# Second layer's attention and coupling network in one block, with the coupling's first half in the attention's drain

## The edit

The two blocks become one. The steps of the last sequence are written out: its scores and context carry the coupling's transposes and its first matrix layer of the first half between them, and its output projection comes between the layers of the coupling's first and second run. For the last sequence alone the reciprocals are not sent through DRAM: eight matmuls with matrices of ones and zeros (`of_pair`, built by eight small copies when the block starts) write them, repeated, into the PSUM tile that the maxima used. The coupling reuses PSUM tiles and SBUF of the attention (`probs`, `values`, the first layer's expert weights). VectorE takes sums, moments and moves in another order, the mean of the twisted input is taken from half the channels, `cur` of the third cycle is formed from a twisted `cur` rather than from a scaled `x3`, and the last root, scaling and move go group by group, some of them on ScalarE and VectorE.

```diff
-def l1_layer(nc, k, rden_d, x1_d, eout_d):
+def second_layer(nc, k, rden_d, x1_d, eout_d, out):
...
@@ @block.sync
-                if real(b - 1):
+                if real(b - 1) and b < B:
                     sp.wait_ge(rden_sb, b)
-                    sp.dma_start(rden_d, rden[:, :]).then_inc(rden_out, 16)
+                    sp.dma_start(rden_d[b % 2], rden[:, :]).then_inc(rden_out, 16)
...
@@ @block.tensor
+            def spread_reciprocals(j):
+                if j == 0:
+                    pe.wait_ge(of_pair_set, QUADS * 2)
+                    pe.wait_ge(rden_sb, B)
+                    pe.wait_ge(x3T_sb, GROUPS)
+                at_least(pe, divided, (B - 1) * QUADS + j - 1)
+                for e in two:
+                    last = pe.matmul(by_query[:, j % 2, e * N:(e + 1) * N], of_pair[:, j, e, :], rden[:, :], start=True, stop=True)
+                last.then_inc(spread_ps, 1)
...
+            def last_step():
+                b = B - 1
+                scores_by_key(b, 2)
+                context(b, 0)
+
+                scores_by_key(b, 3)
+                context(b, 1)
+                denominators(b, 0)
+                turn(0, 0)
...
+                context(b, 6)
+                turn(0, 3)
+
+                context(b, 7)
+                denominators(b, 3)
+
+            def first_run():
+                layer1(0, 1)
+                layer1(0, 2)
+                spread_reciprocals(0)
+                spread_reciprocals(1)
+                layer2(0, 0)
+                layer1(0, 3)
+                spread_reciprocals(2)
+                spread_reciprocals(3)
+                global_layer(0, 0)
+                project(B - 2, 0)
+                global_layer(0, 1)
+                project(B - 2, 1)
+                global_layer(0, 2)
+
+            def second_run():
+                layer2(0, 1)
+                turn(1, 0)
+                turn(1, 1)
+                layer3(0)
+                project(B - 1, 0)
+                project(B - 1, 1)
+                layer1(1, 0)
+                turn(1, 2)
+                layer4(0)
...
+            def run(n):
+                layer2(n - 1, 1)
+                turn(n, 0)
+                if n == HALVES:
+                    global_layer(1, 0)
+                turn(n, 1)
+                layer3(n - 1)
...
@@ @block.vector
+            def last_step():
+                reciprocals(B - 2)
+                add_attention(B - 3)
+                third_input(B - 3)
+                set_up()
+                for g in range(GROUPS):
+                    token_sums(0, g)
+                reciprocals(B - 1)
+                for j in range(QUADS):
+                    divide(B - 2, j)
+
+            def first_runs():
+                for j in range(QUADS):
+                    divide(B - 1, j)
+                add_attention(B - 2)
+                third_input(B - 2)
+                global_part(0)
+                token_sums(1, 0)
+                token_sums(1, 1)
+                add_attention(B - 1)
+                couple(0)
+                third_input(B - 1)
+                move_first(0, 0)
+                move_first(0, 1)
+                token_sums(1, 2)
+                move_first(0, 2)
+                move_first(0, 3)
+                mean_squares()
+                token_sums(1, 3)
+                global_part(1)
+                couple(1)
...
+            last_factors(0, slice(0, GB), 1, 0)
+            last_scale(0)
+            last_move(0, 0)
+            last_factors(0, slice(GB, HB), 2, 2)
+            dve.wait_ge(by_pool, 1)
+            last_move(0, 1)
+            couple(5)
+            variances(1)
...
```

More of the change, by code:

```diff
@@ new lines, in second_layer @@
+        (g1, g2, g3), (gb1, gb2, gb3), spread = k["gc_w"], k["gc_b"], k["spread"]
+        g3_rep = sb("g3_rep", [F3, P], FP32)
+        of_pair = sb("of_pair", [P, QUADS, 2, P], FP32)
+        spread_g, spread_t = sb("spread_g", [P, 1], FP32), sb("spread_t", [P, 1], FP32)
+        x3T = [sb(f"x3T{i}", [P, W], FP32) for i in range(GROUPS)]
+        h1 = [sb(f"h1_{i}", [P, W], FP32) for i in range(GROUPS)]
+        h2 = [sb(f"h2_{i}", [P, W], FP32) for i in two]
+        h3 = sb("h3", [P, W], FP32)
@@ new lines, in second_layer @@
+        both, squares = sb("both", [P, 2, HB], FP32), sb("squares", [P, 2, HB], FP32)
+        moments = sb("moments", [P, 2, ALL], FP32)
+        mean_t, mean_sq = sb("mean_t", [P, ALL], FP32), sb("mean_sq", [P, ALL], FP32)
+        var, rstd = sb("var", [P, HB], FP32), sb("rstd", [P, HB], FP32)
+        factors, shift = sb("factors", [P, 2, ALL], FP32), sb("shift", [P, ALL], FP32)
+        ps_t = [by_query[:, i, :] for i in two]
+        ps_1 = [ps_m[:, :], by_key[:, 0, :]]
+        ps_2 = [by_key[:, 1, :], ps_c[:, :, :].rearrange("p e n -> p (e n)")]
@@ L1075, in _ @@
             steps(step)
+            for g in range(HALVES * GROUPS):
+                sp.wait_ge(normed[g], 1)
+                sp.dma_start(out[g * W:(g + 1) * W, :].rearrange("(j p) c -> p j c", p=P),
+                             result[:, g * GB:(g + 1) * GB, :]).then_inc(stored, 16)
+            sp.wait_ge(stored, 16 * HALVES * GROUPS)
         @block.tensor
@@ new lines, in turn @@
+            def turn(n, g):
+                src, s = (x3 if n < HALVES else cur), n % HALVES
+                if n == 0:
+                    pe.wait_ge(max_done, B * PRE)
+                elif n == 1:
+                    pe.wait_ge(divided, B * QUADS)
+                    pe.wait_ge(x3_step, (B // 2 + 2 * g + 2) * X3)
+                else:
+                    pe.wait_ge(moved, (n - 2) * GROUPS + g + 1)
+                at_least(pe, x3T_sb, n * GROUPS + g - 1)
+                for j in range(GB):
+                    last = pe.transpose(ps_t[g % 2][:, j * P:(j + 1) * P], src[:, s * HB + g * GB + j, :], ident[:, :])
+                last.then_inc(t_ps, 1)
@@ new lines, in layer1, with layer2 @@
+            def layer1(n, g):
+                pe.wait_ge(x3T_sb, n * GROUPS + g + 1)
+                if n == 0 and g == 0:
+                    pe.wait_ge(rows_sb, B * 2)
+                elif n == 0 and g == 1:
+                    pe.wait_ge(p_sb, B * PRE)
+                at_least(pe, h1_sb, n * GROUPS + g - 1)
+                pe.matmul(ps_1[g % 2], w1[:, :], x3T[g][:, :], start=True, stop=True).then_inc(h1_ps, 1)
+            def layer2(n, i):
+                pe.wait_ge(h1_sb, n * GROUPS + 2 * i + 2)
+                if n == 0 and i == 1:
+                    pe.wait_ge(ctx_sb, B * QUADS)
+                at_least(pe, h2_sb, (n - 1) * 2 + i + 1)
+                for u in two:
+                    last = pe.matmul(ps_2[i][u * F2:(u + 1) * F2, :], w2[:, :], h1[2 * i + u][:, :], start=True, stop=True)
+                last.then_inc(h2_ps, 1)
@@ new lines, in layer3, with layer4 @@
+            def layer3(n):
+                pe.wait_ge(h2_sb, n * 2 + 2)
+                if n == 0:
+                    pe.wait_ge(g_sb, G)
+                at_least(pe, tanh_sb, n)
+                for i in two:
+                    last = pe.matmul(ps_3[i * F2:(i + 1) * F2, :], w3[:, :], h2[i][:, :], start=True, stop=True)
+                last.then_inc(h3_ps, 1)
+            def layer4(n):
+                pe.wait_ge(h3_sb, n + 1)
+                for j in range(GB):
+                    last = pe.matmul(ps_z[:, j:HB:GB], h3[:, j * P:(j + 1) * P], w4[:, :], start=True, stop=True)
+                last.then_inc(z_ps, 1)
@@ new lines, in last_step @@
+            def last_step():
[6 more added lines that the diff above has]
+                turn(0, 0)
+                scores_by_key(b, 4)
+                context(b, 2)
+                scores_by_key(b, 5)
+                context(b, 3)
+                denominators(b, 1)
+                turn(0, 1)
+                scores_by_key(b, 6)
+                context(b, 4)
+                layer1(0, 0)
+                scores_by_key(b, 7)
+                context(b, 5)
+                denominators(b, 2)
+                turn(0, 2)
+                context(b, 6)
+                turn(0, 3)
+                context(b, 7)
+                denominators(b, 3)
@@ L1252, in _ @@
+            for b in range(-4, B - 1):
+                step(b)
+            last_step()
+            first_run()
+            second_run()
+            for n in range(HALVES, RUNS):
+                run(n)
+            layer2(RUNS - 1, 1)
+            layer3(RUNS - 1)
+            layer4(RUNS - 1)
         @block.scalar
@@ new lines, in copy_out, with scale_last @@
+            def copy_out(n, g):
+                act.wait_ge(t_ps, n * GROUPS + g + 1)
+                at_least(act, h1_ps, (n - 1) * GROUPS + g + 1)
+                if 0 < n <= HALVES:
+                    act.wait_ge(summed, (n - 1) * GROUPS + g + 1)
+                act.activation(x3T[g][:, :], ps_t[g % 2], ACT.Copy).then_inc(x3T_sb, 1)
+            def scale_last(s, g, blocks):
+                for j in blocks:
+                    t = s * HB + g * GB + j
```

(206 more changed lines are left out.)

512 lines of the change are left out of this document (162 added, 350 removed).

## What the kernel has to compute

```python
q, k, v = x @ Wq, x @ Wk, x @ Wv                       # 16 heads, 8 channels each in q and k, 64 in v
attn = softmax(where(causal, -inf, q @ k.T / sqrt(8)))
x = layernorm(x + (attn @ v) @ Wo)                     # "x3" in the kernel, 4096 tokens x 128

gf = sigmoid(g3(gelu(g2(gelu(g1(x.mean(over tokens)))))))      # one number per sequence
out = x
for _ in range(3):
    tf = sigmoid(w4(gelu(w3(gelu(w2(gelu(w1(out))))))))        # one number per token, 128-128-64-32-1
    coupling = 0.1 + adaptive_range * (0.7 * gf + 0.3 * tf - 0.5) * 2.0
    o_r, o_i, p_r, p_i = split(out, 4)
    out = out + coupling * concatenate([p_r, -p_i, -o_r, o_i])
x = layernorm(x + out)
```

## Baseline

| | |
|---|---|
| time, median of 3 runs | 943.27 us (940.21 to 946.65) |
| the profiled execution | 940.97 us, span 939.2 us |
| busy: PE, DVE, ACT, POOL | 84%, 60%, 49%, 33% |
| last sequence's steps (two, almost empty) | about 804 to 846 us of the span |
| coupling block | about 848 us to the end |

### Profiler output for the unedited kernel

How to read it: one execution, slowest core, us unless ns; L and a number is a source line. 1 busy time by engine, 2 the same in 40 slices (tenths; PEclk the granted TensorE clock), 3 DMA queues, 4 the chain that set the end, 5 groups by cost and what they waited for, 6 DMA issues and landing times. The chain is left out here.

```text
span 939.2 us, 19825 instructions
## 1 busy us (share of the span) xinstructions
PE 787.7 (84%) x7317; PEld 445.9 (47%) x7317; DVE 560.2 (60%) x1572; ACT 464.4 (49%) x734; POOL 311.9 (33%) x460
## 2 busy tenths in 40 slices
PE   1588999998938999359999999999999999848981
PEld 0234444444425778224555555555555555534430
DVE  4558999999541111244667666666667766333584
ACT  0467888877812222025545544444545545305662
POOL 3022333333327000334444434344444332204135
PEclk9989999999958999778999999999999999977996
DMA  1275333333205554121444333334444332220003
GB/s 26 71 236 132 91 94 100 96 94 90 68 28 126 149 146 117 50 76 46 98 97 97 83 85 80 81 72 92 91 96 97 86 86 52 51 51 0 1 1 89
DMA packets 111707, 78.06 MB, mean 83 GB/s; under 512 B 12272, under 2 KB 103088, under 8 KB 111616
## 3 DMA queue, kind: packets, MB, share of 16 engines
q1 hardware_dynamic: 107984, 71.16, 30.5%
q0 software_dynamic: 3344, 5.56, 2.2%
q10 hardware_dynamic: 288, 0.13, 0.1%
HBM read 37.86 MB, written 13.63 MB: 55 GB/s over the span
## 5 line engine op out<-in xcount | busy, mean ns | idle before, releaser
L1383 DVE TENSOR_REDUCE l_neg_max<-l_by_query 128x6 bf16<-128x768 f32 x128 | 122.6, 958 | 130.5 <-PE l_by_query L1129 129.8
L1455 POOL TENSOR_SCALAR_AFFINE_SELECT l_probs<-l_probs 128x512 f32<-128x512 f32 x128 | 89.4, 698 | 186.9 <-ACT l_probs L1258 186.8
L494 ACT ACTIVATE l_probs<-l_ps_s,minus_bound 128x1024 f32<-128x1024 f32 x128 | 137.9, 1116 | 2.9 <-PE l_ps_s L368 1.9
L1258 ACT ACTIVATE l_probs<-l_by_key 128x768 f32<-128x768 f32 x128 | 103.8, 811 | 66.2 <-PE l_by_key L1159 61.9
L1174 PE MATMUL l_ps_c<-l_probs,l_values 128*64 128x256 f32 (+1 forms) x1024 | 113.5, 343 | 0.0
L1198 PE MATMUL l_ps_v<-w_o,l_ctx 128*128 128x128 f32 x512 | 69.2, 292 | 15.3 <-DVE l_ctx L1401 15.3
L1174 PEld LDWEIGHTS l_ps_c<-l_probs,l_values 128*64 128x64 f32 x1024 | 62.9, 138 | 39.7 <-issue 21.2
L383 PE MATMUL l_ps_o<-l_probs,l_vpad 128*32 128x256 f32 x1024 | 80.9, 399 | 0.2
L1105 PE MATMUL l_ps_v<-w_v,l_xT 128*128 128x512 f32 x128 | 72.9, 652 | 0.4 <-ACT l_values L1279 0.4
L1198 PEld LDWEIGHTS l_ps_v<-w_o,l_ctx 128*128 128x128 f32 x512 | 63.2, 201 | 21.1 <-DVE l_ctx L1401 15.7
L1279 ACT ACTIVATE l_values<-l_ps_v 128x512 f32<-128x512 f32 x64 | 38.1, 596 | 60.0 <-PE l_ps_v L1105 59.0
(11 more groups left out here) (246 smaller groups left out, 1448.7 us busy)
## 6 DMA issues: line engine op xcount, KB each, us to landing
l_rrep<-rden_d SPq DMA_DIRECT2D x32, 512.0 KB
q_ring<-l_parts SPq DMA_DIRECT2D x192, 64.0 KB
k_ring<-l_parts SPq DMA_DIRECT2D x192, 64.0 KB
w<-in_L_ffn_w_dram SPq DMA_DIRECT2D x32, 256.0 KB, 2.9
disp_d<-zeros SPq DMA_DIRECT2D x8, 320.0 KB, 3.5
l_xin<-in_L_attn_x_dram SPq DMA_DIRECT2D x16, 128.0 KB, 2.9
l_xr<-in_L_attn_x_dram SPq DMA_DIRECT2D x16, 128.0 KB, 2.3
x_d<-l_x SPq DMA_DIRECT2D x16, 128.0 KB, 2.1
```

The costliest lines, as they stand in the source:

```text
L494: act.activation(probs[c % RING][:, :], ps_s[c % 2][:, :], ACT.Exp, bias=k["minus_bound"][:, :], scale=SCALE).then_inc(probs_sb, 1)
L1258: act.activation(probs[c % P_RING][:, :, 0:N + P], by_key[:, :, 0:N + P], ACT.Exp, scale=SCALE).then_inc(p_sb, 1)
L1383: dve.tensor_reduce(neg_max[:, :, half, :, h].rearrange("p a u -> p u a"), by_query[:, :, 0:3 * P].rearrange("p u (a q) -> p u a q", a=3), ...
L1455: pool.affine_select(out=corners, in_=corners, compare_op=ALU.is_ge, fill=0.0, base=0, pattern=[[0, 4], [1, P]], channel_multiplier=-1).th ...
```

## Measured

New time over old: 0.9706, so faster.

The changed kernel takes 916.49 us (median of 4 runs, 912.72 to 917.22) against 943.56 us (4 runs, 940.21 to 946.65): ratio 0.9706, 95% interval 0.9663 to 0.9748. The profiled execution took 916.08 us, its span is 914.4 us.

The account below looks back on a forecast made before the run. The prediction took the attention's end as bound first by latency, then by TensorE. It summed 24 - 4 + 1.5 + 4.5, less 1, to about 25 to 28 us off, forecasting 916 us, between 909 and 925.

Parts of the forecast that it names:

- The last reciprocals' trip through DRAM holds the division until 834.0, and the coupling's first transposes start only at 848.64: Attention's end in the kernel before: set first by latency, then by TensorE, with the transposes behind the projection and block's end.
- The coupling's work laid into the last scores adds 3 us: Attention's last scores: transposes and one layer add 3 us on TensorE, so the denominators end near 818.5.
- The second half's first run is through near 846 to 848 us instead of 872.35, 24 us out: Coupling's start: TensorE's new order at full-clock durations ends near 846, or 848 with small waits, taking about 24 us out.
- 3 to 4 us given back in the run in which the second global network waits for VectorE's last token sums, behind four moves: Coupling's second global network: waiting for VectorE's last token sums behind four moves costs 3 to 4 us.
- Later runs 1 to 2 us shorter: Coupling's later runs: near 10.4 us each, bound by TensorE; VectorE's moments leaving its path before the last runs saves 1 to 2.
- 4 to 5 us at the last coupling factor: Kernel's end: the factor no longer waits from 920.87 until 925.77 for the first half's final moves, worth 4 to 5 us.
- 1 us for the eight copies at the start: Block's start: the copies cost 1 us, subtracted from the gain.
- The sum of 25 to 28: Whole kernel: 24 - 4 + 1.5 + 4.5, less 1 for the copies, gives a gain of about 25 to 28 us.
- The way to the other side: Interleaved chains: waits keep TensorE's clock at half speed, doubling four 9.6 us runs, about 955 us; slower by over 1%: 0.01.

## Review

### Why the prediction was right

**The main cause.** In the kernel before, TensorE stood idle or ran at the low clock between the attention's last scores and the end of the coupling's first pass over the second half of the tokens. Take as mark the last reduction of the attention's maxima, up to which the code is all but the same. From there that stretch fell from 72.4 to 48.3 us: 24.1 of the 28.9 us that came off between the mark and the end of the span (139.2 to 110.4). TensorE's idle time in it fell from 23.2 to 3.6 us; its busy time fell from 49.2 to 44.6, at a granted clock of 1.00 instead of 0.81. The waits of 15.3 us for divided contexts and of 5.4 us where all engines met between the two blocks shrank to single waits of 1.8 and 0.7. No one edit does this. One way to share out the 28.9 us, by kernels with one part changed at a time where there is one ("picking matmuls" are those that repeat the last reciprocals into PSUM in place of their trip through DRAM; "interleaving" is the coupling's work laid into the attention's last steps):

| part | us | shown by |
|---|---|---|
| projection and division of the last sequence but one moved behind what starts the last reciprocals | 6.5 | this order alone in the kernel before: 139.2 to 132.7 us from the mark |
| one block: no meeting of the engines (5.5), clock then stays up in the first run (3.7) | 9.2 | read from the rows of two kernels, the one with the order alone and the changed one with interleaving and picking undone; no run takes out the meeting alone |
| picking matmuls and interleaving, together | 7.4 | the two undone together: 117.7, neither undone: 110.4 |
| last coupling factor no longer behind the first half's final moves, and a shorter final part | 5.2 | last tanh to the end, in the same two kernels: 18.6 and 13.5 |
| runs in between | 0.6 | first tanh to last tanh, the same two: 54.4 and 53.8, hardly clear of the noise |

The shares hang on the order in which the parts are taken, as some cover the same wait: picking matmuls alone, put into the kernel before, took 8.4 us off (139.2 to 130.8), more than the new order alone.

**Step by step.**

- *The last reciprocals' trip through DRAM holds the division until 834.0, and the coupling's first transposes start only at 848.64.* True of the profile before, but only half of why the division was late. The reciprocals themselves started 23.1 us from the mark, because a projection ahead of them in TensorE's order waited for the trip before; with the order alone changed they started at 15.5. The division then started 28.1 us from the mark instead of 34.0; with the order left and the trip alone replaced by picking matmuls it started at 28.4. The prediction summed TensorE's new order and so had the gain of the order in its total without naming it. With the trip put back into the changed kernel, it needed 110.8 instead of 110.4 us from the mark: once the order is right and other work is there, the trip costs nothing measurable.
- *The coupling's work laid into the last scores adds 3 us.* Measured 3.2: reciprocals at 18.9 us from the mark against 15.7 with the interleaving undone.
- *The second half's first run is through near 846 to 848 us instead of 872.35, 24 us out.* It was through at 852.3; less the 4.05 us by which the mark stood later that is 848.2, so 24.1 us out. The way of reckoning held: in a stretch in which TensorE hardly waits, the sum of its new order at full-clock durations gives the time. It did contain one wait that the prediction did not name, 1.8 us before the first picking matmul, whose condition also asks for three of the four divisions of the sequence before.
- *3 to 4 us given back in the run in which the second global network waits for VectorE's last token sums, behind four moves.* Mis-sized: that run took 12.3 us (852.29 to 864.60) against 10.4, so 1.9, and TensorE waited 0.7 for the sums; the moves took 5.4. Most of the other 1.2 is the network itself, 0.9 us of matmuls that stood ahead of this run before.
- *Later runs 1 to 2 us shorter.* Measured 1.5 in the three that follow: 31.5 against 33.0.
- *4 to 5 us at the last coupling factor.* Measured 4.9: it now starts 0.04 us behind the end of its tanh.
- *1 us for the eight copies at the start.* Nothing: they take 1.16 us, but VectorE waits there for the gathered rows anyway. From the first instruction of the second layer to its first sum passed 4.82 us before and 4.77 after.

The sum of 25 to 28 was thus 1 to 4 us short of the 28.9 behind the mark, the over-sized give-back and the copies making most of it. 27.1 us came off the medians. That the median of 916.49 lies within half a microsecond of the 916 that was named is luck: the four runs of the changed kernel lie between 912.72 and 917.22, and two terms were off by 1 us or more.

**The way to the other side** was that waits between the interleaved chains hold the clock at half speed. The changed kernel has a granted clock of 1.00 in every stretch from 800 to 900 us. The risk was real in size, though: with the trip put back, one wait of 2.72 us was followed by a projection at 0.55 that took 6.66 instead of 3.84 us. Of the two levels, 1.2 and 2.4 GHz, 0.55 is the lower one for nearly the whole stretch. The Trainium skill, in "TensorE: Matmul & The Clock Gate", Part 1, says that a hardware monitor passes only half of the clock's pulses while the engine has been little used and all of them once it is active. The rows agree: the same 32 projection matmuls took 3.84 us at 1.00 in the changed kernel and 6.68 at 0.55 in the kernel before.

### What to carry to other kernels

In a drain, look first at what stands in an in-order queue ahead of the start of the longest chain: moving one projection on TensorE and one division on VectorE behind the instructions that feed the last reciprocals gave 6.5 us, nearly as much as picking matmuls and interleaving together (7.4). Two ways to cover one wait do not add: with the order right, picking gave 4.9 us and interleaving 6.9, together 7.4. And a place where all engines meet costs its wait and then the clock of what follows, 5.5 and 3.7 us here. Of the 5.4 us in the kernel before, 3.1 were VectorE's and GpSimd's last sum and norm, with TensorE idle, and 2.3 passed after the last instruction of any engine.

### What the runs showed of the hardware

- Keeping TensorE busy with matmuls whose results nobody reads shortened the kernel before by 6.0 us from the mark (ratio 0.9936, 0.99 to 0.9972). A fifth of the change's gain was thus open to a kernel with no shorter path at all.
- The granted clock fell around one short wait: with the trip through DRAM put back into the changed kernel, TensorE was 9.66 of 10 us busy at 1.00 (827 to 837 us), then stood idle for 2.72 us (838.1 to 840.8), and the clock was 0.80 in 837 to 842 and 0.55 in the 5.4 us behind, at back-to-back matmuls. It was 1.00 again in the 4.6 us after that.
- Much of the spread between runs arises before the second layer. Its first instruction starts between 383.5 and 391.0 us over the eight profiles, and from there to the last reduction of maxima passed 415.2 to 416.6 us, but for one kernel (the one before with picking alone) with 413.6. In the profile before, the clock was back at 1.00 in 290 to 294 us, at the start of the experts' matmuls; in the one after, where these matmuls started 0.9 us later, it was still 0.50 there and 0.59 in 294 to 298, on the same instructions:

```profile
290.00:294.00 4.00, 3.37 (x16) 2.17 (x14) 0.49 (x1) 1.41 (x2) 4.00 (x10) 1.00 0.68 131
```

```profile
290.00:294.00 4.00, 3.37 (x9) 1.99 (x8) 0.49 (x1) 1.41 (x2) 4.00 (x9) 0.50 0.55 112
```

  The 3.9 us by which the second layer then began later are most of the difference between the 28.9 us gained in that layer and the 24.8 between the two spans.
